# Attention scores by 32-row strip products, the mask added by GpSimd, and other head and end work in an eight-core transformer kernel

## The chip, the cores and the metric

The kernel runs on the eight cores of one Trainium2 chip, one batch element on each; the cores don't exchange data. Each core has TensorE (matrix products into the eight banks of PSUM), VectorE, ScalarE and GpSimd (element work; only GpSimd has no access to PSUM), and queues that start DMA transfers, here those of SyncE (SP) and ScalarE. The metric is the device time in microseconds of the slowest core. Rows of the trace are of core 5, the slowest of the profiled execution.

## What is computed

A chain of four layers over x of (8, 512, 512), of which the second is the large one:

```python
x = rotate_pairs(x, theta, phi)                       # L0: x0*ct + x1*st, x1*ct - x0*st, ...
emb = silu(sin_cos(timestep)) @ W_ada + b_ada         # L1
scale, shift = split(emb)
x = layernorm(x) * (1 + scale) + shift
q, k, v = x @ Wq + bq, x @ Wk + bk, x @ Wv + bv       # 16 heads of 32
scores = q @ k.T / sqrt(32) + attention_bias          # bias: (16, 512, 512) for each element
scores = where(mask, -inf, scores)
x = x + (softmax(scores) @ v) @ Wo + bo
h = layernorm(x) * g2 + beta2
x = x + gelu2(h @ W1 + b1) @ W2 + b2                  # 512 -> 2048 -> 512
x = adapter(x)                                        # L2: 512 -> 128 -> expert -> 512, layernorm
x = relu(x + dt * (-grad(A x) + 0.5 * grad2(B x)))    # L3: differences along rows and columns
```

## The kernel before

Each engine runs a list written out by hand; semaphores join them. Tokens lie in T = 4 tiles of 128, 16 heads in four groups of GH = 4. Attention goes through 64 units: unit u is one head of one tile of queries, four units (the heads of a group) are a step s, 16 steps in all (u = 4s + head, s = 4g + t). The common clock of all lists is the slot t; each engine's loop does in slot t what is due: TensorE the scores of unit t, the turn (four 128x128 transposes of the softmax numerators) of unit t - 3, and in every fourth slot the context product and the spread of the reciprocals of an earlier step. Between them, by slot, stand the projections of Q and K of later groups (`slot_project`: 12 products each in full), the values V in slots 1 to 4 (12 products each) and the output products with Wo (`slot_oa`).

Full-precision operands of the scores, projections and feed-forward are split in two parts, hi (rounded by ScalarE) and lo (the rest, by VectorE), and three products hi·hi, hi·lo, lo·hi stand for one. A head has 32 rows, so three products of 32 rows would do for a unit. The first eight units do so. For the later ones, DMA copies of 64 KB (`stack`, L357) put the three parts of a head under one another in `q_stack` and `k_stack`, 96 rows, and one product does the unit's scores (L895). SP issues most of these copies, ScalarE those of the first K.

The mask: for even units (and unit 1) TensorE adds it, with a bf16 product of the identity and `masked_add` into the same bank (L902). For the 31 units of `ON_POOL`, 3, 5, 7, ..., GpSimd adds it to the bias tile in SBUF (L437). VectorE's pass `bias_and_max` (L599) adds scores and bias and takes the maximum; ScalarE takes the exponent (L745); ScalarE (three heads) and VectorE (one, L608) copy the turned tiles out of PSUM.

Bias comes in 1 MB loads, one for each step, into a ring of SLOTS = 5 steps (`load_bias`, L323): the first five from SP, later ones from ScalarE's queue when a step has been turned.

PSUM: three banks of scores used in turn (`ps_s`), two for turns (`ps_p`), two for context and reciprocals (`ps_x`, one for every other step), one for projections (`ps_m`). `job_bank` (L331) says which bank a job uses; TensorE waits in `bank_free` until the bank's last job has been taken.

W1 of the feed-forward comes in four quarters of four tiles. VectorE casts each tile (`round_w1`, L639) from slots 14, 30, 43 and 53 on. The rest, raw less rounded (`rest_w1`, L354), is taken by GpSimd for quarters 0 and 3 and by VectorE for 1 and 2, one slot after the cast.

The head of the kernel: TensorE keeps busy with products of the identity (`keep_warm`, L970), adds `ada_row` through a one-row product, then W_ada's 16 (L978), turns x, and projects K and Q of group 0. VectorE standardises x (L516). Q of group 1 is projected in slot -1, K of group 1 in slot 0.

The end: of the last tile, GpSimd multiplies the two column grids by the field (L1225), VectorE makes the row fields dn and up (L1354) and the slope (L1361), TensorE joins them in three banks (L1515) with two groups of `keep_warm` products between (L1522), and ScalarE's Relu and the stores follow in the order `ENDS`.

## Time and profile before

| | us |
|---|---|
| median of 3 runs | 313.54 |
| lowest, highest | 304.98, 313.57 |
| the profiled execution, its own time | 304.98 |
| its span on the slowest core (core 5) | 303.2 |
| spans of all eight cores | 296.0 to 303.2 |
| mean granted TensorE clock of the cores | 0.977 to 0.987 |
| TensorE, VectorE, ScalarE, GpSimd busy on core 5 | 282.7, 217.6, 145.3, 96.5 |

The page and the trace come from one execution. A busy time is the time in which an engine had an instruction in work; TensorE's instructions overlap, so their single durations add up to more. "PEclk" is the clock granted to TensorE, 1.00 for 2.4 GHz and 0.50 for 1.2. The releaser of a wait is the one that came last by the profile, and "issue" means that the profile shows none. Weight loads are rows of their own (PEld).

### The profile page before, as it was taken

Reading aid. Unit: us, or ns where it says so; the run is one execution under the profiler, and the core shown is the slowest. Engines: PE = TensorE matmul, PEld = TensorE weight load, DVE = VectorE, ACT = ScalarE, POOL = GpSimd, SP = SyncE. Lnnn points to the kernel's source line nnn. Section 1 sums busy time; section 2 is a strip of 40 time slices with the busy share of each in tenths; the row PEclk is TensorE's granted clock in tenths of the full one; section 3 lists DMA queues with packets and bytes.
Section 4 is the critical chain, followed back from the end, with each engine's and each line's share of the span. In section 5 each row is a group of like instructions: output and inputs, shape, how many; then the busy total and the mean of one; then the engine's idle time right before and its main releaser. Section 6 shows DMA issues by size and latency. Waiting matters only on the chain. (4 is left out here: it accounts for less than half of the span.)

```text
span 303.2 us, 5253 instructions; the slowest of 8 cores (296.0 to 303.2 us)
## 1 busy us (share of the span) xinstructions
PE 282.7 (93%) x1911; PEld 210.4 (69%) x1911; DVE 217.6 (72%) x474; ACT 145.3 (48%) x295; POOL 96.5 (32%) x95
## 2 busy tenths in 40 slices
PE   7998999997799879997998999999999999998994
PEld 7757767675576657664666799888888878776451
DVE  4758596556566776589888872888874979696890
ACT  4428432387267846654878363566661312021202
POOL 1243649600683232324360220000000225526470
PEclk9799999999599979999999999999999999999999
DMA  6999999999989982993404003884308000110103
GB/s 141 367 278 284 305 291 198 220 209 293 300 224 276 307 222 85 304 307 117 179 3 138 5 1 105 208 305 148 140 6 305 0 2 6 30 39 0 36 0 138
DMA packets 25563, 49.45 MB, mean 163 GB/s; under 512 B 2857, under 2 KB 3381, under 8 KB 25410
## 3 DMA queue, kind: packets, MB, share of 16 engines
q1 hardware_dynamic: 19154, 36.80, 42.4%
q10 hardware_dynamic: 6384, 12.32, 14.3%
q8 instruction: 15, 0.25, 0.3%
q14 instruction: 10, 0.08, 0.1%
HBM read 41.74 MB, written 1.05 MB: 141 GB/s over the span
## 5 line engine op out<-in xcount | busy, mean ns | idle before, releaser
L599 DVE CUSTOM_DVE_ANT_0 at_probs<-shared,at_probs 128x512 f32<-128x512 f32 x64 | 43.8, 687 | 33.3 <-PE shared L902 26.7
L745 ACT ACTIVATE at_probs<-at_probs,at_neg_max 128x512 f32<-128x512 f32 x64 | 46.4, 724 | 30.4 <-DVE at_neg_max L599 30.1
L437 POOL TENSOR_TENSOR at_probs<-at_probs,at_masked_add 128x512 f32<-128x512 f32 x31 | 36.1, 1188 | 58.7 <-DMA at_probs<-in_fside_Bx16xSxS 58.7
L1512 PE MATMUL ff_acc<-weights,ff_act_hi 128*128 128x512 f32 x128 | 42.2, 411 | 0.0
L1058 PE MATMUL shared<-h_hi,weights 128*128 128x512 f32 (+1 forms) x152 | 41.0, 356 | 0.3 <-PEq L370 0.3
L912 PE MATMUL at_ps_p<-padded,at_probs 128*128 128x128 f32 x256 | 40.0, 280 | 0.6 <-ACT at_probs_t L754 0.6
L912 PEld LDWEIGHTS at_ps_p<-padded,at_probs 128*128 128x128 f32 x256 | 32.7, 145 | 10.1 <-issue 4.8
L754 ACT COPY at_probs_t<-at_ps_p 128x512 f32<-128x512 f32 x48 | 27.9, 581 | 20.3 <-PE at_ps_p L912 20.0
L897 PE MATMUL shared<-at_k_stack,at_q_stack 96*128 96x512 f32 x56 | 30.2, 540 | 7.1 <-issue 7.1
L1058 PEld LDWEIGHTS shared<-h_hi,weights 128*128 128x128 f32 x152 | 26.9, 188 | 4.6 <-issue 0.5
L1512 PEld LDWEIGHTS ff_acc<-weights,ff_act_hi 128*128 128x128 f32 x128 | 23.4, 188 | 6.2 <-issue 1.4
L1058 PE MATMUL shared<-h_lo,weights 128*128 128x512 f32 (+1 forms) x76 | 27.0, 356 | 0.0
L1512 PE MATMUL ff_acc<-weights,ff_act_lo 128*128 128x512 f32 x64 | 25.3, 395 | 0.0
L858 PE MATMUL at_ps_m<-weights 128*128 128x512 f32 x84 | 25.1, 425 | 0.0
L1208 POOL TENSOR_TENSOR x<-x,ff_rows 128x512 f32<-128x512 f32 x4 | 5.9, 1484 | 60.2 <-PE ff_ps_t L1473 60.2
L1420 ACT ACTIVATE ff_act<-shared,columns 128x512 f32<-128x512 f32 x16 | 11.1, 691 | 19.7 <-PE shared L1058 18.3
L897 PEld LDWEIGHTS shared<-at_k_stack,at_q_stack 96*128 96x128 f32 x56 | 10.8, 194 | 12.7 <-issue 11.0
L1282 DVE TENSOR_TENSOR ff_act_lo<-ff_act,ff_act_hi 128x512 fp32r<-128x512 f32 x16 | 11.0, 691 | 10.6 <-ACT ff_act_hi L1420 10.5
L928 PE MATMUL at_ps_x<-at_probs_t,at_v_sb 128*32 128x128 f32 x512 | 18.2, 285 | 0.0
L858 PE MATMUL at_ps_m<-at_wo,at_ctx_t 128*128 128x512 f32 x28 | 15.0, 617 | 2.7 <-DVE x L648 2.7
L858 PEld LDWEIGHTS at_ps_m<-weights 128*128 128x128 f32 x84 | 14.8, 194 | 3.1 <-issue 0.8
L858 PE MATMUL at_ps_x<-weights 128*128 128x512 f32 x60 | 15.6, 403 | 1.2 <-DVE weights L574 1.2
(229 smaller groups left out, 531.5 us busy)
## 6 DMA issues: line engine op xcount, KB each, us to landing
at_probs<-in_fside_Bx16xSxS ACTq DMA_DIRECT2D x11, 1024.0 KB, 10.0
raw<-in_L_cond_W SPq DMA_DIRECT2D x6, 1024.0 KB, 7.8
at_probs<-in_fside_Bx16xSxS SPq DMA_DIRECT2D x5, 1024.0 KB, 19.4
at_w_ada<-in_L_cond_W_ada SPq DMA_DIRECT2D x4, 512.0 KB, 9.9
ff_raw<-in_L_cond_W SPq DMA_DIRECT2D x2, 1024.0 KB, 5.8
at_q_stack<-at_q_hi SPq DMA_DIRECT2D x24, 64.0 KB, 8.4
at_k_stack<-at_k_hi SPq DMA_DIRECT2D x24, 64.0 KB, 7.1
x<-in_x SPq DMA_DIRECT2D x2, 512.0 KB, 6.9
```

Of the source, the lines that this page charges most:

```text
L437: g_.tensor_tensor(tile, tile, masked_add[:, s % T, :], ALU.add).then_inc(bias_masked, 1)
L599: v.tensor_tensor_reduce(tile, ps_s[u % SCORE_BANKS][:, :], tile, -1.0, 3.0e38, ALU.add, ALU.min, neg_max[s % 2][:, head:head + 1]).then_i ...
L745: nc.scalar.activation(tile, tile, ACT.Exp, scale=-1.0, bias=neg_max[s % 2][:, head:head + 1], accum_out=sums[s % 2][:, head:head + 1]).th ...
L754: nc.scalar.copy(probs_t[s % 2][:, head, :, :].rearrange("p t k -> p (t k)"), ps_p[u % 2][:, :]).then_inc(turned_taken[u % 2], 1)
L858: product = nc.tensor.matmul(job_bank(n)[:, :], lhs, rhs, start=(k == 0), stop=(k == len(products) - 1))
L897: product = nc.tensor.matmul(ps_s[u % SCORE_BANKS][:, :], lhs, rhs, start=(k == 0), stop=u in ON_POOL and k == len(products) - 1)
L912: last = nc.tensor.transpose(ps_p[u % 2][:, t * P:(t + 1) * P], probs[:, u % RING, t * P:(t + 1) * P], ident[:, :])
L928: last = nc.tensor.matmul(ps_ctx[s % 2][head * DH:(head + 1) * DH, :], v_sb[:, t, col:col + DH], probs_t[s % 2][:, head, t, :], start=(t = ...
L1058: last = nc.tensor.matmul(shared.banks[i % SCORE_BANKS][:, tokens], lhs, rhs, start=(k == 0 and tokens.start == 0), stop=(k == len(pairs) ...
L1282: v.tensor_tensor(acts[1][:, i, :], act32[:, i % 2, :], acts[0][:, i, :].bitcast(F32), ALU.subtract).then_inc(act_split, 1)
L1420: nc.scalar.activation(out, ps_f[i % 3][:, :], ACT.Gelu_apprx_sigmoid, bias=columns[:, COL_B1 + i:COL_B1 + i + 1]).then_inc(gelu_made, 1)
L1512: last = nc.tensor.matmul(acc[n % 2][:, :], lhs, rhs, start=(i == 0 and k == 0), stop=(i == FT - 1 and k == 2))
```

## The change

- Scores: `scores(s)` does a whole step at once, 12 products on the 32-row strips of `q_parts` and `k_parts`, the four heads in turn for each of the three pairs, into four banks, one for each head. It waits until all units of the step before have been passed. `scores_ready` is now one semaphore for each head. The stacks and their copies go; the parts of Q and K get two buffers.
- Mask: GpSimd adds it for units 4 to 63 (60 units); TensorE only for step 0.
- PSUM: the fourth score bank comes from the second `ps_x`. Contexts and reciprocals of all steps share one bank, so a step's context waits until the last one's has been taken; the jobs of Q, K and V of the first groups are dealt out anew over `ps_x` and `ps_m`.
- Bias ring of 8 steps, the first eight loaded by SP. The first quarter of W1 is loaded before bias 3; SP waits for the scaled residual before Wo and bias 5. Turn and copy come four slots after the scores, not three.
- W1: all rests on VectorE (`W1_ON_POOL` is empty).
- Head: 3 instead of 10 warm-up products before W_ada; `ones` and `ada_row` have 128 rows, zero but the first; x is standardised by ScalarE, with an offset that VectorE and GpSimd make; the scale row is signalled before the shift row. The residual's tiles are scaled in slots 0, 1, 2, 2.
- End: the last tile's column fields are multiplied by VectorE, from PSUM; 2 `keep_warm` products instead of 4 and 6; the order of the last stores is 1, 2, 3, 0.

The diff, cut to what the text speaks of:

```diff
-ENDS = (1, LAST, 2, 0)
+ENDS = (1, 2, LAST, 0)
...
-SLOTS = 5
+SLOTS = 8
 RING = SLOTS * GH
 SCORE_BANKS = 3
 
 
-TURN, TAKE, CONTEXT, TAKE_CTX = 3, 3, 9, 11
+TURN, TAKE, CONTEXT, TAKE_CTX = 4, 4, 9, 11
...
-W1_ON_POOL = (0, QUARTERS - 1)
-W1_AT, W1_LOADED = (14, 30, 43, 53), (8, 11, 14)
-W1_FIRST_REST = 23
-
-ON_POOL = range(3, UNITS, 2)
+W1_ON_POOL = ()
+W1_AT, W1_LOADED = (14, 30, 43, 53), (3, 6, 9)
+
+ON_POOL = range(GH, UNITS)
...
-WARM_UP, KEEP_WARM = (16, 10, 0, 0, 2, 2, 12), (4, 6)
+WARM_UP, KEEP_WARM = (16, 3, 0, 0, 2, 2, 12), 2
...
-        ps_s = shared.banks
+        ps_s = shared.banks + [bank("ps_s3")]
         ps_p = [bank(f"ps_p{i}") for i in range(2)]
 
-        ps_x = [bank(f"ps_x{i}") for i in range(2)]
-        ps_ctx, ps_recip = ([bank[:, n * P:(n + 1) * P] for bank in ps_x] for n in range(2))
+        ps_x = bank("ps_x")
+        ps_ctx, ps_recip = ([ps_x[:, n * P:(n + 1) * P] for n in pair] for pair in ((0, 1), (2, 3)))
...
-                return (ps_m, ps_p[0], ps_m, ps_p[1], ps_x[0], ps_p[0], ps_m, ps_x[1])[n - JOB_O[0]]
-            if n in (JOB_K0 + 1, JOB_K0 + 2):
-                return ps_x[JOB_K0 + 2 - n]
-            if n >= JOB_QK or n % 2 == 0:
+                return (ps_m, ps_p[0], ps_m, ps_p[1], ps_s[GH - 1], ps_p[0], ps_m, ps_x)[n - JOB_O[0]]
+            if n >= JOB_QK:
                 return ps_m
-            return ps_x[1] if n > JOB_K0 else ps_x[0]
+            return (ps_m, ps_x, ps_x, ps_m, ps_x, ps_m, ps_x, ps_m)[n - JOB_Q0]
...
-                for s in range(STEPS):
-                    if s < SLOTS:
-                        load_bias(sp, s)
-                    else:
-                        sp.wait_ge(probs_turned, GH * (s - SLOTS) + GH)
+                for s in range(SLOTS):
+                    load_bias(sp, s)
                     if s == 0:
                         sp.dma_start(rows[:, ROW_BV:ROW_BO + 1, :], a["attention_rows"][ROW_BV:ROW_BO + 1].partition_broadcast(P)).then_inc(rows_in, 16)
-                    for group, which, heads in STACK_AT.get(s, []):
-                        stack(sp, group, which, heads)
-                    if s in W1_LOADED:
-                        load_w1(W1_LOADED.index(s) + 1)
-                    if s == SLOTS - 1:
-                        stack(sp, 0, 0, range(GH))
+                    if s == 2:
                         load_w1(0)
-                        stack(sp, 1, 0, range(GH))
+                    if s == 4:
+                        sp.wait_ge(residual_scaled, T)
                         sp.dma_start(wo[:, :, :], by_tiles("L1_cond_Wo")).then_inc(wo_in, 16)
-                        stack(sp, 1, 1, range(GH))
+                    if s == 5:
                         sp.dma_start(shared.ids[:, :], a["expert_ids"].partition_broadcast(P)).then_inc(shared.expert_in, 16)
                         sp.dma_start(shared.experts[:, :, :], a["experts_t"]).then_inc(shared.expert_in, 16)
-                        sp.dma_start(rows[:, ROW_G2:ROW_BETA2 + 1, :], a["attention_rows"][ROW_G2:ROW_BETA2 + 1].partition_broadcast(P)).then_inc(norm_rows_in, 16)
+                sp.dma_start(rows[:, ROW_G2:ROW_BETA2 + 1, :], a["attention_rows"][ROW_G2:ROW_BETA2 + 1].partition_broadcast(P)).then_inc(norm_rows_in, 16)
+                for q, s in enumerate(W1_LOADED, 1):
+                    sp.wait_ge(probs_turned, GH * (s + 1))
+                    load_w1(q)
...
+                    pool.wait_ge(rstd_made, t + 1)
+                    pool.wait_ge(means_negated, t + 1)
+                    g_.tensor_tensor(offset[:, t:t + 1], minus_mean[:, t:t + 1], rstd[:, t:t + 1], ALU.mult).then_inc(offset_made, 1)
...
                 for u in ON_POOL:
-                    if u == W1_FIRST_REST:
-                        rest_w1(pool, nc.gpsimd, 0)
                     masked(u)
-                rest_w1(pool, nc.gpsimd, QUARTERS - 1)
...
+                        dve.wait_ge(stats_made, 2 * t + 2)
+                        v.tensor_scalar(minus_mean[:, t:t + 1], moments[:, t, 0:1], -1.0, None, ALU.mult).then_inc(means_negated, 1)
...
-                    if t < HX:
-                        for i in range(t * HX, (t + 1) * HX):
+                    if t < LAST:
+                        for i in range(t, T if t == LAST - 1 else t + 1):
...
+                for t in range(T):
+                    act.wait_ge(offset_made, t + 1)
+                    nc.scalar.activation(x1[:, t, :], x1[:, t, :], ACT.Identity, scale=rstd[:, t:t + 1], bias=offset[:, t:t + 1]).then_inc(x_ready, 1)
...
-                def scores(u):
-                    s, head = u // GH, u % GH
+                def scores(s):
                     g, t = s // T, s % T
-                    if u == 0:
+                    if s == 0:
                         pe.wait_ge(mask_made, 1)
                         pe.wait_ge(consts, 1)
-                        pe.wait_ge(job_taken, JOB_K0 + 1)
-                    if u == UNSTACKED or g and u % (T * GH) == 0:
-                        for which in range(2):
-                            stacks_landed(pe, g, which)
-                    if u >= SCORE_BANKS:
-                        pe.wait_ge(scores_biased, u - SCORE_BANKS + 1)
-                    if u < UNSTACKED:
-                        rows_of = slice(head * DH, (head + 1) * DH)
-                        products = three([part[rows_of, t * P:(t + 1) * P] for part in q_parts(0)],
-                                         [part[rows_of, :] for part in k_parts(0)])
-                    else:
-                        products = [(q_stack[g % 2][:KR, head, t * P:(t + 1) * P], k_stack[g % 2][:KR, head, :])]
-                    for k, (lhs, rhs) in enumerate(products):
-                        product = nc.tensor.matmul(ps_s[u % SCORE_BANKS][:, :], lhs, rhs, start=(k == 0),
-                                                   stop=u in ON_POOL and k == len(products) - 1)
-                    if u in ON_POOL:
-                        product.then_inc(scores_ready, 1)
-                        return
-                    nc.tensor.matmul(ps_s[u % SCORE_BANKS][:, :], ident_bf[:, :], masked_add[:, t, :],
-                                     start=False, stop=True).then_inc(scores_ready, 1)
+                    if t == 0:
+                        pe.wait_ge(job_taken, job_k(g) + 1)
+                    if s:
+                        pe.wait_ge(scores_biased, GH * s)
+                    for k, (i, j) in enumerate(((0, 0), (0, 1), (1, 0))):
+                        for head in range(GH):
+                            rows_of, alone = slice(head * DH, (head + 1) * DH), GH * s + head in ON_POOL
+                            product = nc.tensor.matmul(ps_s[head][:, :], q_parts(g)[i][rows_of, t * P:(t + 1) * P], k_parts(g)[j][rows_of, :],
+                                                       start=(k == 0), stop=alone and k == 2)
+                            if alone and k == 2:
+                                product.then_inc(scores_ready[head], 1)
+                    for head in range(GH):
+                        if GH * s + head not in ON_POOL:
+                            nc.tensor.matmul(ps_s[head][:, :], ident_bf[:, :], masked_add[:, t, :],
+                                             start=False, stop=True).then_inc(scores_ready[head], 1)
...
-                    if s >= 2:
-                        pe.wait_ge(ctx_taken, s - 1)
+                    if s:
+                        pe.wait_ge(ctx_taken, s)
...
-                    if n == LAST:
-                        pool.wait_ge(cols_read, 1)
-                    elif n:
+                    if n and n < LAST:
                         pool.wait_ge(cols_added, n)
-                    for u in range(2):
+                    for u in range(2 if n < LAST else 0):
...
+                    if n == LAST:
+                        dve.wait_ge(cols_read, 1)
+                        for u in range(2):
+                            v.tensor_tensor(cols[:, u, 1:D + 1], by_col[:, t, u, :], f, ALU.mult).then_inc(cols_made, 1)
...
-                def keep_warm(n):
-
-                    for _ in range(KEEP_WARM[n]):
+                def keep_warm():
+
+                    for _ in range(KEEP_WARM):
...
-                keep_warm(0)
+                keep_warm()
...
-                keep_warm(1)
```

## Rows read from the trace of the kernel before

**Rows 1.** The page, busy us, share of the span and instructions.

```profile
PE 282.7 (93%) x1911; PEld 210.4 (69%) x1911; DVE 217.6 (72%) x474; ACT 145.3 (48%) x295; POOL 96.5 (32%) x95
```

**Rows 2.** Busy time by windows cut at step boundaries of attention, core 5.

```profile
core 5: us, PE busy (x) PEld busy (x) DVE busy (x) ACT busy (x) POOL busy (x), PEclk, DMA share, GB/s
62.08:68.77 6.69, 6.69 (x73) 5.14 (x72) 3.72 (x13) 5.46 (x15) 0.00 (x0) 1.00 1.04 213
68.77:87.99 19.22, 15.07 (x141) 11.35 (x140) 11.09 (x32) 10.19 (x27) 9.35 (x8) 0.82 0.97 278
87.99:100.52 12.53, 11.87 (x135) 8.68 (x134) 8.70 (x28) 9.87 (x27) 4.77 (x5) 1.00 0.97 270
100.52:117.92 17.40, 14.46 (x141) 10.98 (x140) 12.53 (x36) 10.30 (x27) 7.02 (x6) 0.90 0.69 196
117.92:132.64 14.72, 13.93 (x136) 8.91 (x135) 9.54 (x31) 10.37 (x27) 2.28 (x2) 1.00 0.94 276
132.64:143.12 10.48, 9.41 (x109) 6.25 (x107) 10.48 (x22) 4.89 (x12) 5.24 (x4) 1.00 0.56 165
143.12:166.00 22.88, 20.39 (x221) 14.04 (x217) 19.45 (x62) 18.79 (x48) 7.39 (x6) 1.00 0.36 122
sum 103.92, PE 91.82 PEld 65.35 DVE 75.50 ACT 69.88 POOL 36.05; mean PE 13.12 PEld 9.34 DVE 10.79 ACT 9.98 POOL 5.15
```

**Rows 3.** Waits, 60 to 100 us: us in total, times, longest us.

```profile
PE shared L897 <- issue: 4.2, 1, 4.2
```

**Rows 4.** Instructions in time order: start us, us, engine; a context load group.

```profile
118.92 0.81 PEld L928 LDWEIGHTS at_ps_x<-at_probs_t,at_v_sb 128*32 128x32 f32 x32 [0.17 <-issue]
```

**Rows 5.** The same view: weight loads, strips at 52 us, three products at 180 us.

```profile
52.48 0.18 PEld L897 LDWEIGHTS shared<-at_first_k_hi,at_first_q_hi 32*128 32x128 f32 x1 [0.35 <-issue]
...
180.61 0.19 PEld L1058 LDWEIGHTS shared<-h_lo,weights 128*128 128x128 f32 x1
...
180.95 0.19 PEld L1058 LDWEIGHTS shared<-h_lo,weights 128*128 128x128 f32 x1
```

**Rows 6.** The same view: GpSimd masks, ScalarE exponents, VectorE passes and a cast.

```profile
47.90 10.12 POOL L437 TENSOR_TENSOR at_probs<-at_probs,at_masked_add 128x512 f32<-128x512 f32 x9
...
53.80 0.69 DVE L599 CUSTOM_DVE_ANT_0 at_probs<-shared,at_probs 128x512 f32<-128x512 f32 x1 [0.52 <-PE shared L902]
...
62.05 0.72 ACT L745 ACTIVATE at_probs<-at_probs,at_neg_max 128x512 f32<-128x512 f32 x1
...
62.82 0.72 ACT L745 ACTIVATE at_probs<-at_probs,at_neg_max 128x512 f32<-128x512 f32 x1
...
90.77 0.68 DVE L599 CUSTOM_DVE_ANT_0 at_probs<-shared,at_probs 128x512 f32<-128x512 f32 x1
...
91.38 0.68 DVE L599 CUSTOM_DVE_ANT_0 at_probs<-shared,at_probs 128x512 f32<-128x512 f32 x1
...
111.27 0.41 DVE L639 CAST weights<-raw 128x512 fp32r<-128x512 f32 x1
```

**Rows 7.** The same view, 138 to 142 us: GpSimd and VectorE together.

```profile
138.72 2.72 POOL L437 TENSOR_TENSOR at_probs<-at_probs,at_masked_add 128x512 f32<-128x512 f32 x2 [1.71 <-DMA at_probs<-in_fside_Bx16xSxS]
...
139.03 1.40 DVE L354 TENSOR_TENSOR weights<-raw,weights 128x512 fp32r<-128x512 f32 x1
...
140.35 1.37 DVE L639 CAST weights<-raw 128x512 fp32r<-128x512 f32 x1
```

**Rows 8.** The same view, the head of the kernel.

```profile
10.01 3.99 PE L970 MATMUL at_ps_x<-padded 128*128 128x128 f32 x20
13.79 7.22 PE L978 MATMUL at_ps_p<-at_w_ada,at_silu 128*128 128x512 f32 x16
...
32.66 3.81 PE L858 MATMUL at_ps_x<-weights 128*128 128x512 f32 x16
...
34.50 0.75 DVE L557 SCALAR_TENSOR_TENSOR at_first_k_lo<-at_ps_x,columns,at_first_k_hi 128x512 fp32r<-128x512 f32 x1
```

**Rows 9.** The same view, the end of the kernel.

```profile
288.57 1.40 DVE L1354 SCALAR_TENSOR_TENSOR ff_by_row<-ff_by_row,ff_half_dt,ff_ps_u 128x512 f32<-128x512 f32 x2
...
290.46 1.60 PE L1522 MATMUL ff_ps_t<-padded 128*128 128x128 f32 x12
...
291.30 1.72 DVE L1361 TENSOR_TENSOR ff_mix_grid<-ff_q 128x512 f32<-128x512 f32 x1
```

More of the change, by code:

```diff
@@ L977, in cond_rows @@
                     for c, out in enumerate((scale_row, shift_row)):
[L978 to L979 removed]
+                        product = nc.tensor.matmul(out[:, :], lhs, rhs[:, c * D:(c + 1) * D], start=start, stop=stop)
+                        if stop:
+                            product.then_inc(cond_made, 1)
                 pe.wait_ge(ones_made, 2)
```

93 lines of the change are left out of this document (31 added, 62 removed).

## The prediction

> **What bounds the kernel now.** I read the page's busy times first [rows 1]: TensorE, at 93% of the span, is the engine in front, and from about 180 us on (the feed-forward, which the change leaves alone) it never pauses. The stage to look at is attention from VectorE's pass of unit 8 (62.08 us) to the end of unit 63 (166.0). I cut it at step boundaries [rows 2]: 103.9 us for 14 steps of four units, 7.4 each, TensorE busy for 91.8, VectorE 75.5, ScalarE 69.9, GpSimd 36.1. The reader is to see how unlike the pieces are. Units 12 to 19 took 19.2 us, with TensorE idle for 4.1 of them and a mean granted clock of 0.82; units 28 to 35 took 17.4, 2.9 idle, at 0.90; the last 16 units took 22.9, or 5.7 a step. The waits give the reason of the first two: TensorE once stood 4.2 us in front of a score product with no engine named [rows 3]. Units 16 and 32 are the first to need the stacks of groups 1 and 2, and those 64 KB copies are queued behind megabyte loads. After each gap the clock is low for a while. So DMA lies behind the slowest steps, and TensorE's own work behind the others.
>
> **TensorE's part of the change.** A 512-column product with its weight load costs 0.233 us (16 in 3.81, [rows 8]), a turn of 128 columns about 0.11, context with spread about 1.25 a step. Before, four units cost four scores and, on the mean, two masks: 6 x 0.233 = 1.4. After, they cost 12 products on 32-row strips, the heads taken in turn, so that neighbours stand on different strips. Do these overlap? The context products, on four column strips, load 32 in 0.81 us, 0.025 each [rows 4]: strips do work side by side. What need not shrink is the loading of 128 columns of weights: of 256-column products three take 0.34, 0.113 each, and there the loads set the pace [rows 5]. I take 12 x 0.113 = 1.36 us. The bounds are 12 x 0.233 = 2.8 (no overlap) and 3 x 0.233 = 0.7 (full); the loads' row is of the same weights' width, so it is the nearest. Going into strips leaves a load gap of 0.35 [rows 5], now once a step: 1.7 in all. So TensorE's time for a step does not fall: 1.7 + 16 x 0.11 for turns + 1.25 = 4.75, plus 0.233 for each projection product and 2 x 0.43 for each output product ([rows 8]: 16 full-precision halves in 7.2).
>
> The Trainium skill ("TensorE: Matmul & The Clock Gate", Measured speedup vs the span model) gives 3.07 times for four row strips at 512 columns. By it the twelve take 12 x 0.233 / 3.07 = 0.91, an estimate from that page, and each step that TensorE bounds would be 0.45 shorter. It carries nothing of my sum.
>
> **A new wait.** The four score banks are filled in one burst, and the burst waits until VectorE has passed the whole step before. Head 0 is ready only with the ninth product, so VectorE stands about 1.4 us behind each step's last pass, less 0.3 of small work; its copies, its rests and, through them, ScalarE are queued behind that. Its own step is four passes at 0.61 [rows 6], a 0.60 copy and 0.4 of small ones, 3.45; with 1.1 for the burst and 0.5 for the turn that it copies, 5.1. ScalarE needs four exponents at 0.77, three copies, a small copy and a DMA issue, 5.5 [rows 6]. A step with nothing else is then 5.6.
>
> **VectorE and GpSimd.** All 16 tiles of W1 now have their rest taken on VectorE, 0.60 beside the 0.34 that a cast adds; eight are new. GpSimd masks 60 units, not 31, at 1.12 each (nine in 10.12, [rows 6]): 68 us. It starts when the residual is done, at about 53 us, and works nearly without pause until about 130. [rows 7] show what that does. With two masks running, VectorE's rest took 1.40 and the cast behind it 1.37; the cast at 111.27, with GpSimd idle, took 0.41. So these wait for the running mask, and between two of them the next mask gets in. Passes and copies, with one input in PSUM, stay at 0.69 under the nine masks. A tile costs 2.7 rather than 0.94 then. Of the four W1 windows (units 14 to 18, 30 to 34, 43 to 47, 53 to 57) the first two fall into GpSimd's busy time; the third, from about 133 us, comes just after it.
>
> **The steps, after (and before, [rows 2]).** Units 8 to 11, nine projection products: 4.75 + 2.1 = 6.9 (6.7). Units 12 to 19: 3.9 for units 12 and 13; then 1.5, 3.2, 3.8, 3.8, 1.7 and 0.9 (a 0.61 pass, up to 2.6 for a tile whose wait the pass shortens, 0.6 at units 16 and 17 for small ones or a copy), 18.9 (19.2): the stack gap gone, the lock in its place. Units 20 to 27: 6.0 + 6.9 = 12.9 (12.5). Units 28 to 35, as 12 to 19 with a rest of Q more: 19.5 (17.4). Units 36 to 43, with two and three output products: 6.5 + 7.3 = 13.8 (14.7). Units 44 to 47, VectorE with an undisturbed window: 8.3 (10.5). Units 48 to 63: 6.5 + 7.0 + 6.6 + 5.6 = 25.7 (22.9). Sum 106.0 against 103.9. I add 2 for TensorE's low clock while it waits in the two locked windows, less than [rows 2] show for such stretches before. +4.1.
>
> **Stacks and bias slots.** The stack copies leave the queues; that is worth the gaps counted above. At the 270 to 278 GB/s of [rows 2] a bias megabyte takes 3.8 us against 5.6 a step, and eight slots are far ahead, so after unit 8 no mask waits for DMA. If that cover were gone, a step would cost what units 44 to 47 cost before. SP now waits for the scaled residual, at about 51 us, ahead of Wo and of bias 5; neither is needed before 68. ScalarE's queue loses the stacks of K, 12 issues in the first units, which lie under its idle time. Nothing.
>
> **Up to unit 8.** K of group 0 and Q of group 1 now share bank ps_x. In the 16 products from 32.66 on the last 12 are Q's and begin at about 33.6; now they wait until VectorE has taken K's rest, 34.50 + 0.75 [rows 8]: +1.8 with the hand-over. In exchange the first eight units, each with three strip products, half of them with a mask, and two switches amid projections and values, are two bursts. By queue: the last pass of step 0, behind the four residual tiles and two rests, ends 13.8 us after the first score; V3 and the copy of unit 1 put unit 7 at 22.1 and unit 8 at 23.6. Before it was 62.08 less 36.4, where the 16 products end: 25.7. -2.1.
>
> **Head.** Fourteen of the 20 warm-up instructions go; the 20 took 3.99, 0.2 each and so at the half clock, where those of the tail take 0.12 [rows 8, 9]. The rows of W_ada can start at 11 us instead of 13.6, but at 0.86 each while the clock is low. If it rises at 14.3, 12.4 of 16 are left for 5.3 us: 19.6 instead of 20.4, and x's turns, the rounding and K follow. Standardising on ScalarE and GpSimd's longer chain lie under these rows; uncovered they would be some 2 us. -0.85.
>
> **Tail.** Twenty keep-warm instructions become four. The twelve end at 291.9, while dn, the first half of the 1.40 at 288.57, was there at 289.3 [rows 9]; 16 x 0.12 = 1.9 less in TensorE's chain. The last slope (1.72 where 0.7 is plain, ending at 293.0) stood behind GpSimd's instructions. After, VectorE multiplies the two columns itself, +1.2, and GpSimd is done by 290.8, so the slope comes at 292.2, ahead of TensorE at about 293.9. The store order follows the tiles' order of completion. -1.9.
>
> **The sum.** The profiled execution itself took 304.98 (span 303.2): 304.98 - 0.85 + 1.8 - 2.1 + 4.1 - 1.9 = 306.0. The median of the three shown, 313.54, lies 8.6 above it; my time stands beside the 304.98. About 2%, 6 us, is what a measurement can tell from no change.
>
> **Rivals.**
> 1. The lock bites little, because GpSimd has pauses in the first two windows or VectorE gets in first. For: the rest waits only for what a pass leaves of a mask. Against: 60 masks. Units 12 to 19 then fall to TensorE's 13, 28 to 35 to 14, and the 2 us go: 306.0 - 5.9 - 5.5 - 2 = 292.6, some 294 with VectorE's own waits. Chance 0.22.
> 2. The other side: strips do not overlap. 2.8 a burst is +1.44 on the ten steps outside the windows: 320. It decides from +0.5 a burst on, 311. The column strips speak against it. 0.13.
> 3. The burst makes TensorE, VectorE and ScalarE wait in turn, 0.5 more in each of 14 steps: 313. For: reckoned as above, TensorE's work in the old steps is some 8% under their times. 0.15.
> 4. Weight loads of different strips overlap too, 0.9 a burst: ten steps by 0.45, 301.5. The context loads, 0.025 for 32 columns, are no faster per column than 0.113 for 128, which speaks against it. The skill's figure above gives this time. 0.10.
> 5. My forecast, alone 300 to 312: 0.40.
> Faster by over 2%: rival 1, and 0.08 from the low ends of 4 and 5: 0.30. Slower: 0.13, 0.12 of rival 3 and 0.05 of mine: 0.30. Within: 0.40. The range 293 to 318 leaves out most of rival 2 and the low end of 1. That the change does not do what it says I leave aside: the products and queues are written out.
>
> **What would show it.** Right: twelve strip loads in about 1.4 us; rests and casts over 1 us in the first two windows, near 0.7 and 0.4 in the last; GpSimd busy without pause to 130 us; no gap at units 16 and 32; a stall at Q of group 1; slope products about 1.9 earlier. Wrong: a burst of 2.8, plain steps above 6.2, undisturbed rests, or masks that VectorE waits for.

## The result, and the profile after

The changed kernel took **324.64 us** (median of 12 runs), the kernel before beside it 305.33 (median of 12). In some executions, among them this profiled one (cores 2, 3, 6 and 7) and nearly all of e5 to e12, part of the cores ran at a lowered clock; so the ratios leave such executions out where enough others remain (not for e9 to e12, whose ratios come out too high by it), I read the changed kernel on cores 0, 1, 4 and 5, and the table of experiments, whose medians are over all executions, also has the median span of the cores with a mean clock over 0.92. The ratio is 1.059, 95% interval 1.0513 to 1.0668. It is slower, and 324.64 lies above my range of 293 to 318. The profiled execution took 335.4. The page's busy line and clock line (core 3, the slowest), and the list of cores (span, mean granted clock):

```profile
PE 286.4 (86%) x1964; PEld 212.6 (64%) x1964; DVE 251.0 (75%) x485; ACT 148.8 (45%) x299; POOL 119.4 (36%) x118
...
PEclk9986678865558868877889999999999999999999
```

```profile
core 0: 311.0 us, clock 0.960
core 1: 316.0 us, clock 0.932
...
core 4: 304.4 us, clock 0.954
core 5: 317.4 us, clock 0.929
```

Against [rows 1], VectorE is busy for 33 us more on core 3 (251.0 against 217.6), 27 more on core 5 (244.9) and 16 more on core 4 (234.0), though it was given only eight more rests and two small multiplications, about 6 us. And four cores that do the same work, at a mean clock of 0.93 to 0.96, take 304 to 317 us: something strikes some of them and not others. Its place is seen in the instructions in time order; on core 5, after the pass of unit 12:

```profile
53.12 40.15 POOL L402 TENSOR_TENSOR at_probs<-at_probs,at_masked_add 128x512 f32<-128x512 f32 x36
...
69.43 0.69 DVE L559 CUSTOM_DVE_ANT_0 at_probs<-shared,at_probs 128x512 f32<-128x512 f32 x1 [2.37 <-PE shared L853]
...
70.05 23.24 DVE L585 TENSOR_TENSOR at_recip<-at_recip,at_spoilt 128x4 f32<-128x4 f32 x1
...
93.34 0.65 PE L893 MATMUL at_ps_x<-padded,at_recip 128*32 128x128 f32 x8 [21.20 <-DVE at_recip L585]
...
94.00 0.72 ACT L705 ACTIVATE at_probs<-at_probs,at_neg_max 128x512 f32<-128x512 f32 x1 [22.10 <-DVE at_neg_max L559]
```

The join of two 128x4 tiles, an operation of 0.16 us, took 23.24. It ends at 93.29, and GpSimd's 36 masks, 1.12 us each without a pause, end at 93.27. TensorE waits 21.20 us for the join and ScalarE 22.10 for the pass queued behind it. So the join waited through 21 masks. What ends the stall is that GpSimd runs dry: the ring has eight steps, its next bias can only be loaded once VectorE moves. On all seven cores with a long join it ended within 0.03 us of the end of GpSimd's unbroken run. The page shows the same group for core 3, 16 joins:

```profile
L585 DVE TENSOR_TENSOR at_recip<-at_recip,at_spoilt 128x4 f32<-128x4 f32 x16 | 30.5, 1906 | 0.0
```

The longest join was 25.5 us on core 3, 25.4 on 7, 23.3 on 1, 23.2 on 5, 21.7 on 2 and 6, 11.4 on 0 and 1.1 on 4. Before, none was over 1.43 us on any core. The windows of core 5 (columns as in [rows 2]) show what lies behind the stall, and those of core 4 what the change costs without it:

```profile
69.40:93.30 23.90, 2.74 (x44) 2.12 (x43) 23.87 (x5) 1.88 (x4) 23.87 (x22) 0.61 0.41 126
93.30:98.60 5.30, 4.22 (x29) 2.71 (x30) 4.71 (x15) 3.55 (x9) 0.00 (x0) 0.50 0.13 7
98.60:108.20 9.60, 8.56 (x81) 6.40 (x82) 8.00 (x18) 5.26 (x13) 5.60 (x4) 0.83 0.31 108
```

```profile
62.90:69.40 6.50, 6.50 (x80) 4.76 (x79) 5.54 (x14) 4.70 (x13) 6.50 (x7) 1.00 0.94 273
69.40:89.10 19.70, 14.96 (x152) 11.13 (x153) 18.91 (x36) 11.02 (x28) 19.70 (x16) 0.82 0.76 261
89.10:101.30 12.20, 12.19 (x146) 9.25 (x147) 9.16 (x27) 9.73 (x25) 12.20 (x12) 0.87 0.74 256
101.30:122.50 21.20, 14.64 (x152) 10.54 (x153) 19.72 (x36) 10.96 (x26) 20.99 (x17) 0.85 0.33 107
122.50:137.40 14.90, 14.83 (x147) 9.62 (x147) 9.99 (x30) 9.62 (x24) 4.52 (x4) 0.87 0.34 130
137.40:145.20 7.80, 6.18 (x77) 3.91 (x73) 7.55 (x21) 5.01 (x13) 0.00 (x0) 1.00 0.01 3
145.20:166.60 21.40, 19.72 (x270) 13.69 (x267) 20.13 (x64) 17.07 (x43) 0.00 (x0) 1.00 0.30 100
```

On core 5 TensorE is busy for 2.74 of 23.90 us, and comes back at half clock, 0.50. From unit 8 to the first product of the feed-forward core 5 took 134.2 us and core 4 120.3. The difference, 13.9, is the 23 of the stall less what comes back: with the masks up to unit 39 already made, units 16 to 63 took 80.9 us on core 5 and 88.8 on core 4. The kernel before took 112.2 us from unit 8 to that product on core 4 and 118.4 on core 5, so core 4 lost about 8 us there although no long wait struck it.

### The profile page after: what moved, and what is told of

It reads as the page before. It is cut to its first block and busy times, and to the rows that moved or that the text cites. A ratio compares the mean times of both kernels' runs of the same rounds, so it can differ in the third digit from the quotient of the medians.

```text
span 333.6 us, 5298 instructions; the slowest of 8 cores (304.4 to 333.6 us)
## 1 busy us (share of the span) xinstructions
PE 286.4 (86%) x1964; PEld 212.6 (64%) x1964; DVE 251.0 (75%) x485; ACT 148.8 (45%) x299; POOL 119.4 (36%) x118
## 5 line engine op out<-in xcount | busy, mean ns | idle before, releaser
L402 POOL TENSOR_TENSOR at_probs<-at_probs,at_masked_add 128x512 f32<-128x512 f32 x60 | 70.2, 1200 | 31.9 <-DMA at_probs<-in_fside_Bx16xSxS 31.8
L559 DVE CUSTOM_DVE_ANT_0 at_probs<-shared,at_probs 128x512 f32<-128x512 f32 x48 | 32.8, 683 | 22.0 <-PE shared L853 15.4
L869 PEld LDWEIGHTS at_ps_p<-padded,at_probs 128*128 128x128 f32 x256 | 34.1, 158 | 19.1 <-issue 12.6
L869 PE MATMUL at_ps_p<-padded,at_probs 128*128 128x128 f32 x256 | 44.2, 314 | 1.2 <-DVE at_probs_t L568 1.0
L714 ACT COPY at_probs_t<-at_ps_p 128x512 f32<-128x512 f32 x48 | 27.9, 583 | 19.5 <-PE at_ps_p L869 19.3
L821 PE MATMUL at_ps_m<-weights 128*128 128x512 f32 x96 | 33.6, 490 | 0.0
L585 DVE TENSOR_TENSOR at_recip<-at_recip,at_spoilt 128x4 f32<-128x4 f32 x16 | 30.5, 1906 | 0.0
L893 PE MATMUL at_ps_x<-padded,at_recip 128*32 128x128 f32 x128 | 7.2, 302 | 22.8 <-DVE at_recip L585 22.8
L821 PEld LDWEIGHTS at_ps_m<-weights 128*128 128x128 f32 x96 | 21.5, 241 | 4.5 <-issue 1.3
L394 POOL TENSOR_TENSOR rstd<-moments,eps 128x1 f32<-128x1 f32 x8 | 1.8, 220 | 57.7 <-DVE moments L617 45.5
L885 PE MATMUL at_ps_x<-at_probs_t,at_v_sb 128*32 128x128 f32 x512 | 20.4, 309 | 0.0
L821 PE MATMUL at_ps_x<-weights 128*128 128x512 f32 x48 | 16.5, 489 | 3.6 <-DVE weights L534 2.1
L1237 DVE TENSOR_TENSOR ff_act_lo<-ff_act,ff_act_hi 128x512 fp32r<-128x512 f32 x16 | 11.0, 691 | 11.5 <-ACT ff_act_hi L1379 11.4
## 6 DMA issues: line engine op xcount, KB each, us to landing
at_probs_t<-in_L_cond_Wk SPq DMA_DIRECT2D x1, 1024.0 KB, 13.8
```

What stands on the lines that cost most here:

```text
L402: g_.tensor_tensor(tile, tile, masked_add[:, s % T, :], ALU.add).then_inc(bias_masked, 1)
L559: v.tensor_tensor_reduce(tile, ps_s[head][:, :], tile, -1.0, 3.0e38, ALU.add, ALU.min, neg_max[s % 2][:, head:head + 1]).then_inc(scores_b ...
L585: v.tensor_tensor(recip[s % 2][:, :], recip[s % 2][:, :], spoilt[s % 2][:, :], ALU.add).then_inc(recip_ready, 1)
L714: nc.scalar.copy(probs_t[s % 2][:, head, :, :].rearrange("p t k -> p (t k)"), ps_p[u % 2][:, :]).then_inc(turned_taken[u % 2], 1)
L821: product = nc.tensor.matmul(job_bank(n)[:, :], lhs, rhs, start=(k == 0), stop=(k == len(products) - 1))
L869: last = nc.tensor.transpose(ps_p[u % 2][:, t * P:(t + 1) * P], probs[:, u % RING, t * P:(t + 1) * P], ident[:, :])
```

## The experiments

The runs were made in four groups (e1 to e4, e5 to e8, e9 to e12, e13 and e14), each on another chip, with the kernel before beside each. From e5 to e12 the last column is what can be compared; for e5 to e8 there is no ratio.

| run | what | us, median | ratio, 95% | span, clock over 0.92 |
|---|---|---|---|---|
| before, by group | | 305.3 (beside the change), 305.8, 315.0, 314.9, 306.7 | 1 | 299.7, 299.5, 299.6, 301.8 (the four groups) |
| after | | 324.64 | 1.059 (1.0513 to 1.0668) | 311.1 |
| e1 | after, GpSimd at most 8 units ahead | 308.85 | 1.012 (1.0073 to 1.0167) | 303.6 |
| e2 | after, join in four one-column instructions | 326.55 | 1.0693 (1.0604 to 1.0781) | 317.3 |
| e3 | after, GpSimd masks every other unit | 301.11 | 0.984 (0.9747 to 0.9935) | 296.0 |
| e4 | before, GpSimd masks all units | 311.19 | 1.0196 (1.0093 to 1.0298) | 306.8 |
| e5 | after, at most 16 units ahead | 321.27 | | 307.7 |
| e6 | after, without the small two | 324.51 | | 310.5 |
| e7 | e3, strip products by head | 311.77 | | 296.1 |
| e8 | after, all masks on TensorE | 316.19 | | 297.3 |
| e9 | e3, K of group 0 in another bank | 310.56 | 1.020 (1.0150 to 1.0249) | 295.2 |
| e10 | e9, strip products by head | 310.74 | 1.0196 (1.0033 to 1.0360) | 294.9 |
| e11 | masks around the W1 windows, with e9's bank and e1's bound | 307.82 | 1.012 (1.0007 to 1.0233) | 292.7 |
| e12 | e9, eight rests back on GpSimd | 310.06 | 1.0146 (1.0043 to 1.0248) | 293.5 |
| e13 | e11 again | 298.34 | 0.9728 (0.9663 to 0.9793) | 293.8 |
| e14 | e3 again, beside e13 | 303.58 | 0.9815 (0.9741 to 0.9889) | 297.8 |

With 2% as the bar, the change and e2 are slower than the kernel before, e13 is the one kernel that is faster, e1 is the same, and the other ratios are unclear.

**Is it the unbroken run of masks? (e1, e5)**

```
 def masked(u):
+    if u >= LEAD:                                  # 8 in e1, 16 in e5
+        pool.wait_ge(scores_biased, u - LEAD + 1)
     bias_seen(pool, s)
```

> The changed kernel, with GpSimd held back: the mask of unit u waits until VectorE has passed unit u - 8. No work is left out or added. Theory (starvation): what cost the time is one small VectorE instruction with two operands in SBUF, the join of two 128x4 tiles, that took 23.24 us on core 5 while GpSimd ran 25 masks without a pause, because GpSimd had up to eight steps of bias ready. Held at eight units, GpSimd comes to a stop after at most 8 x 1.12 = 9 us and in the normal course after one or two masks, so no join takes over 3 us, and the slowest core comes to what core 4 of the changed kernel (no join over 1.1 us) shows: 304 us, 301 to 308. Rival (load: 68 us of masks on the shared memory and the low clock slow every step, wherever they stand): the time stays above 315.

> The changed kernel with GpSimd held back 16 units behind VectorE's passes rather than 8 (the mask of unit u waits for the pass of unit u - 16). Theory (the small VectorE instruction is shut out for as long as GpSimd finds masks to add): around unit 12 GpSimd has reached about unit 16 to 19 and may go on to unit 28, so one join takes 8 to 14 us, between the 2.2 of lead 8 and the 23 without a limit; the time comes between 308.9 and 320: 311 to 317. Rival (the length of the run does not matter, only whether it is limited at all): as with lead 8, joins under 3 us and 308 to 310.

With the same work and only a bound on how far GpSimd may run ahead, the time falls from 324.6 to 308.85. The joins as an instruction group by tile (min/median/max in ns), e1 on core 4 and on core 2, then e5 on core 4:

```profile
L587 DVE TENSOR_TENSOR at_recip<-at_recip,at_spoilt x16: 151/156/2148, 63.1 to 170.5; 128x4 f32<-128x4 f32 x16
L587 DVE TENSOR_TENSOR at_recip<-at_recip,at_spoilt x16: 150/157/3637, 64.1 to 171.8; 128x4 f32<-128x4 f32 x16
```

```profile
L587 DVE TENSOR_TENSOR at_recip<-at_recip,at_spoilt x16: 150/157/12505, 63.6 to 178.1; 128x4 f32<-128x4 f32 x16
```

At most 3.6 us at eight units (1.0 to 3.6 by core), 12.5 at sixteen, 25.5 without a limit: the stall grows with the run that GpSimd has before it, and so do the spans in the last column, 303.6, 307.7 and 311.1. At sixteen it struck five cores (8.4 to 12.5 us); on the other three no join was over 1.1. The slowest core of e5 at a clock over 0.92 came to 314.1, inside the 311 to 317, though its median is 321.27. Both rivals fell: load (e1), and that it matters only whether there is a limit (e5). The time of e1 was 0.9 above my 301 to 308, and on three cores a join passed my 3 us. (The text of e1 has 25 masks in the join of core 5; it is 21.)

**Which instructions are shut out? (e2, e6)**

```
-v.tensor_tensor(recip[..], recip[..], spoilt[..], ALU.add).then_inc(recip_ready, 1)
+for head in range(GH):
+    v.tensor_scalar(recip[.., column], recip[.., column], spoilt[.., column], None, ALU.add)...
```

> The changed kernel, with the join done by four instructions of one column each, every one with one tensor operand and the other as a per-partition scalar, so that no VectorE instruction of a step has two tensor operands in SBUF (the W1 rests aside). GpSimd may still run eight steps ahead. Theory (two tensor operands in SBUF are what is starved): the four take about 0.1 us each, no stall near step 2 or 3, 304 us, 300 to 308; the W1 rests, which begin at unit 14, may then be what stalls once, which would give 308 to 318. Rival (any small VectorE instruction that reads and writes SBUF is starved by an unbroken run of masks): one of the four takes about 20 us and the time stays at 318 to 324.

e6 drops `join_spoilt` and `spoil` instead; the reciprocal releases TensorE.

> The changed kernel without two small VectorE instructions of every step: the 128x4 tile that marks rows without a finite score, and its join to the reciprocals, are left out (that part of the computation is missing). GpSimd is not limited. Theory (whatever form next needs the shared access is shut out instead): with the small two gone, VectorE goes on past unit 12 until the first cast or rest of W1, from unit 14 on, and that one takes what is left of GpSimd's run, 12 to 20 us; 314 to 322. Rival (only the tiny 128x4 instructions are shut out, large ones get their turn): no instruction over 3 us, and about 304, as core 4 of the changed kernel.

The view by tile, e2 on core 5 and e6 on core 0:

```profile
L587 DVE TENSOR_SCALAR at_recip<-at_recip,at_spoilt x64: 196/204/214, 62.3 to 186.9; 128x1 f32<-128x1 f32 x64
L574 DVE TENSOR_SCALAR at_spoilt<-at_neg_max x16: 158/160/24265, 55.1 to 182.8; 128x4 f32<-128x4 f32 x16
```

```profile
L599 DVE CAST weights<-raw x16: 412/418/21914, 71.0 to 167.3; 128x512 fp32r<-128x512 f32 x16
```

In e2 the join is free, and the very next instruction, the 128x4 tensor_scalar, is held for 24.27 us. It was so on all eight cores, for 6.5 to 24.3 us. My theory, that two tensor operands are what matters, was too narrow and my 300 to 308 a miss; the rival missed too, since none of the four column instructions was held. In e6 both small ones are gone and the first cast of W1 takes 21.91 us on core 0, 18.8 to 20.0 on three others, and 6.7 to 8.6 on the rest, and the time was 324.51, over my 314 to 322. So the place is taken by whatever comes next of these forms: two tensors in SBUF, or one 128x4 or 128x512 tensor copied or scaled from SBUF to SBUF. Never long were the passes and copies with an operand in PSUM, the 128x4 reciprocal (176 ns at most on core 5) and the one-column instructions (215 at most on any core of e2).

**Which part of the change brings it? (e3, e4, e8)**

```
-ON_POOL = range(GH, UNITS)
+ON_POOL = range(GH + 1, UNITS, 2)     # e3; () in e8; in e4, on the kernel before: range(3, UNITS)
```

> The changed kernel, with GpSimd adding the mask in every other unit only (30 of them) and TensorE in the others, 0.233 us each, two a step. Theory (starvation lasts as long as the run of masks that is ready): GpSimd keeps up with the bias loads from 53 us on, so a run holds only the masks of one or two landed steps; joins up to 5 us, no 20 us stall; +0.47 us of TensorE a step from core 4's 304.4 where TensorE bounds (eight or nine steps): 304 to 309. Rival (run is set by the eight slots): half of 23, 11 us, joins of about 11 us and 310 to 316.

> The kernel before, with one part of the change alone: GpSimd adds the mask in all units from 3 on (61, not 31). TensorE does 30 products fewer, 7 us. The ring is five slots, not eight, and eight rests of W1 stand among the masks. Theory (starvation by the length of the run): a run is at most what five slots leave, 12 to 16 masks, so joins of up to 14 us can come, but the loads behind the stack copies are late in the first steps, so that GpSimd mostly waits for them: joins of 1 to 6 us, and 296 to 306. Rival (masks on GpSimd cost by their load alone): 310 or more with no join over 3 us.

> The changed kernel with all masks added by TensorE, four products a step, and none by GpSimd: the extreme on the other side. No VectorE instruction meets a mask on GpSimd: casts 0.41, rests 0.68, joins 0.16. TensorE has 0.47 us a step more than with half of the masks (301.1). Theory (masks on GpSimd cost through VectorE's blocked instructions, on TensorE 0.233 each): twelve TensorE-bound steps by 0.47 are +5.6, less 0.9 for each of some six blocked instructions: 299 to 306. Rival (TensorE's masks are hidden): 296 or less.

With GpSimd back at every other unit, all the rest of the change gives 0.984 (e3) and 0.9815 (e14): strips, head and end together are a gain, of under 2% by the middle of both intervals. That beats my 304 to 309 and the rival's 310 to 316. No join was over 1.2 us on any core. In e3 GpSimd waits for bias loads 31.5 us on core 0 in attention, which breaks its runs: none on cores 0 and 4 has more than ten masks. The waits there:

```profile
POOL at_probs L402 <- DMA at_probs<-in_fside_Bx16xSxS: 31.5, 8, 9.8
```

The masks alone, put on the kernel before (e4), cost 2% (1.0093 to 1.0298) although they take 7 us of products off TensorE. On seven of eight cores one join at 62 to 65 us took 4.2 to 4.3 us, on the eighth 3.0, and one later join of core 1 took 5.9. On core 4 it ended at 66.44, with GpSimd's run of 17 masks at 66.42. Core 5:

```profile
L625 DVE TENSOR_TENSOR at_recip<-at_recip,at_spoilt x16: 146/154/4196, 64.1 to 171.2; 128x4 f32<-128x4 f32 x16
```

The casts add to it: a core's 16 took 14.6 us in sum rather than 10.5, means of the eight. I had expected 296 to 306 for e4. e8, no mask on GpSimd, has cores of 297.3 beside 296.0 and 297.8 for half: a mask on TensorE costs about what it saves in blocked instructions of VectorE. Its one execution with all cores over 0.92 took 302.07, within my 299 to 306.

**The strips (e7, e10)**

```
-for k, (i, j) in enumerate(((0, 0), (0, 1), (1, 0))):
-    for head in range(GH):
+for head in range(GH):
+    for k, (i, j) in enumerate(((0, 0), (0, 1), (1, 0))):
```

> The changed kernel with GpSimd's masks in every other unit (301.1 us), and the twelve strip products of a step ordered by head, so that three neighbours stand on the same 32 rows, rather than by part, where neighbours stand on different rows. Same products. If strips side by side overlap (the burst took 0.90 us with the parts outermost) and the same strip does not, a burst takes 12 x 0.233 = 2.8 and 1.9 more a step in all steps that TensorE bounds, some 12 of 16: 318 to 326, less what VectorE gains by having head 0 after three products. Rival (the 32-row products are short in themselves, whatever their order): a burst stays at 0.9 to 1.4 and the time at 299 to 304.

> As the run before it in this call, with the strip products ordered by head. With that order alone the burst still took 1.0 us (four strips start within 0.04 us of each other, 145.10 to 145.14) and the steps kept 6.3 us, so the order should not matter: the same time within 1 us. If head 0 ready some 0.3 us earlier frees VectorE, up to 0.3 us in each of the 16 steps: 3 us less at most.

The burst of a step, parts outermost (changed kernel, core 4), then heads outermost (e7, core 4); "shared" is heads 0 to 2, "ps_s" head 3:

```profile
40.78 0.50 PE L853 MATMUL shared<-at_k_hi,at_q_hi 32*128 32x512 f32 x3
...
40.79 0.49 PE L853 MATMUL at_ps_s<-at_k_hi,at_q_hi 32*128 32x512 f32 x1
...
41.12 0.40 PE L853 MATMUL shared<-at_k_lo,at_q_hi 32*128 32x512 f32 x3
...
41.36 0.38 PE L853 MATMUL at_ps_s<-at_k_hi,at_q_lo 32*128 32x512 f32 x1
```

```profile
145.10 0.51 PE L853 MATMUL shared<-at_k_hi,at_q_hi 32*128 32x512 f32 x3 [0.43 <-DVE at_neg_max L559]
145.14 0.49 PE L853 MATMUL at_ps_s<-at_k_hi,at_q_hi 32*128 32x512 f32 x1
...
145.71 0.39 PE L853 MATMUL at_ps_s<-at_k_hi,at_q_lo 32*128 32x512 f32 x1
```

Twelve products take 0.96 and 1.00 us. Ordered by head, head 3's first product is issued tenth and still starts 0.04 us after head 0's: by these starts each strip works through its own products, whatever order they are issued in. The forecast of 318 to 326 missed; the cores over 0.92 are at 296.1 as in e3, and 294.9 beside 295.2 in e10 and e9, the same within 1 us as forecast. So e7 did not make a burst without overlap, and what one would cost was not measured.

**The bank of K (e9), the rests (e12)**

```
-return (ps_m, ps_x, ps_x, ps_m, ...)[n - JOB_Q0]
+return (ps_m, ps_s[GH - 1], ps_x, ps_m, ...)[n - JOB_Q0]
```

> The changed kernel with GpSimd's masks in every other unit (301.1 us), and K of group 0 filled in the fourth score bank, which is idle then, rather than in the bank that Q of group 1 needs. Theory: TensorE's wait of 1.56 us in front of Q of group 1 (36.67 to 38.23) goes, and everything behind it comes 1.5 us earlier: 299 to 300. Rival (values and the first passes set the pace there, so that the wait is hidden): no change beside 301.

TensorE in time order, the changed kernel on core 4 and e9 on core 1:

```profile
35.15 1.08 PE L821 MATMUL at_ps_x<-weights 128*128 128x512 f32 x4
...
37.80 3.06 PE L821 MATMUL at_ps_x<-weights 128*128 128x512 f32 x12 [1.56 <-DVE at_k_lo L517]
```

```profile
35.49 1.07 PE L821 MATMUL at_ps_s<-weights 128*128 128x512 f32 x4
36.39 2.88 PE L821 MATMUL at_ps_x<-weights 128*128 128x512 f32 x12
```

The wait of 1.56 us is gone. Each group of runs had another chip, so the gain is read against the kernel before in the same group: by the last column e9 lies 4.3 us below it, e3 3.7 and e14 4.1. The bank gains 0.2 to 0.6 us by that, not the 1.5 of the theory; the time of 310.56 can't be set beside its 299 to 300.

> The first run of this call, with the rests of the first and the last quarter of W1 on GpSimd again, as in the kernel before. It prices the part of the change that moves eight rests to VectorE. VectorE has 8 x 0.6 = 4.8 us less to do in two windows, GpSimd eight operations of 1.2 more. Theory (TensorE bounds these steps once no long wait is there): the same time within 1.5 us as the first run. Rival (VectorE bounds them): 2 to 4 us less.

e12 (`W1_ON_POOL = (0, QUARTERS - 1)`, with the rests at their old place among the masks) has 293.5 beside e9's 295.2 in the same group, 310.06 beside 310.56: eight rests on VectorE cost 0.5 to 1.7 us, between the two theories.

**The rest of the loss (e11, e13)**

```
-ON_POOL = range(GH, UNITS)
+ON_POOL = [u for u in range(GH, UNITS) if not any(at <= u - 8 < at + DT + 1 for at in W1_AT)]
```

with e1's bound of eight units and e9's bank.

> GpSimd masks 42 units, held at eight units ahead, and TensorE the other 22: those whose mask would be made while VectorE casts and rests W1 (its four windows from units 14, 30, 43 and 53 on). K of group 0 in the fourth score bank. Theory (the 8 us between all masks held back, 308.9, and half of them, 301.1, are casts and rests that wait 0.9 us each for a mask): casts come back to 0.41 and rests to 0.68, TensorE has 12 masks fewer than with half of them on GpSimd: 296 to 300. Rival (the masks hold the passes back in another way, by their lag behind the passes that release them): 302 to 308.

> The kernel with GpSimd's masks around the W1 windows once more, since in its first runs most executions had cores at a clock of 0.89. On its cores at a clock over 0.97 the spans were 289.8 to 295.6, against 294.6 to 300.7 with masks in every other unit and 296.0 to 303.2 for the kernel before. Theory: where no core is held down, the time is 295 to 299, and below that of the kernel beside it in this call by 3 to 6; the ratio to the kernel before 0.965 to 0.98. Rival (the difference of the cores is chance of the DMA's order): 299 to 302, as that kernel.

> The changed kernel with GpSimd's masks in every other unit once more, beside the one above: 299 to 302, ratio 0.975 to 0.99 to the kernel before.

e1 still lay 8 us above e3. Its casts and rests, core 5, and those of e13, core 0:

```profile
L601 DVE CAST weights<-raw x16: 412/1358/1390, 72.5 to 154.5; 128x512 fp32r<-128x512 f32 x16
L334 DVE TENSOR_TENSOR weights<-raw,weights x16: 677/682/1605, 74.5 to 156.0; 128x512 fp32r<-128x512 f32 x16
```

```profile
L601 DVE CAST weights<-raw x16: 417/422/425, 75.2 to 148.2; 128x512 fp32r<-128x512 f32 x16
L334 DVE TENSOR_TENSOR weights<-raw,weights x16: 677/685/695, 76.4 to 149.7; 128x512 fp32r<-128x512 f32 x16
```

In e1 each pass releases a mask, and the cast behind the pass waits for it: 1358 ns against 422. With the 18 masks that would fall beside the windows moved to TensorE only one cast on the eight cores is over 429 ns (1227, core 4), and the time is 298.34, 2.7% below the kernel before. It beats both kernels, and time and ratio are where e13's theory had them; e14 came to 303.58, over its 302, with its ratio inside the forecast. (e11, the same kernel as e13, has 307.82 for a forecast of 296 to 300, and lies 6.9 below the kernel before by the last column, e13 8.0.) The bound of eight units still leaves joins of up to 4.6 us; core 3 of e13:

```profile
L587 DVE TENSOR_TENSOR at_recip<-at_recip,at_spoilt x16: 152/157/4609, 60.9 to 157.6; 128x4 f32<-128x4 f32 x16
```

Against e14 in the same group it gains 4.0 us by the last column, and 2.5 by the medians of the executions that enter the ratios (298.34 and 300.79), less than the 3 to 6 forecast. The cleared casts are a small part of that: e14's casts have medians of 416 to 422 ns, and casts, rests, joins and the 128x4 tensor_scalar together took 27.5 us a core there and 26.4 in e13, means of the eight. An estimate of the rest: 12 masks fewer on TensorE at 0.233 are 2.8, and e9's bank is 0.2 to 0.6. Moving masks away from the casts is what separates e13 from e1, not from e14.

## Why the prediction was wrong

**The step that failed** is the wait behind GpSimd: "these wait for the running mask, and between two of them the next mask gets in", which I made 2.7 us for a W1 tile and 0.6 for the small instructions of units 16 and 17. The collision was rightly named and GpSimd's unbroken work from 53 us on was forecast. But I took the end of the running mask for the end of the wait, since [rows 7] showed nothing longer, and [rows 7] had two masks in a run. A run of 36 is another case: the wait lasted 21 masks. With the run bounded the loss shrank (e1, e5). The Trainium skill ("SBUF — State Buffer", Who interferes with whom) says that whichever of the two issues first gets the port pair that they share for its whole instruction, and the other is fully blocked. The trace agrees that a running mask blocks VectorE, and its 23.24 us show that the loser may go on losing when that mask ends.

The place failed too: I gave VectorE's small instructions to a hidden sum and looked for the price at W1 only. The stall fell on one of 0.16 us that stands in every step.

**Without the stall the terms come out near, in part by luck.** Core 4 had no join over 1.1 us. Its pieces beside my forecast, from the windows above:

| units | forecast | core 4 |
|---|---|---|
| 8 to 11 | 6.9 | 6.5 |
| 12 to 19 | 18.9 | 19.7 |
| 20 to 27 | 12.9 | 12.2 |
| 28 to 35 | 19.5 | 21.2 |
| 36 to 43 | 13.8 | 14.9 |
| 44 to 47 | 8.3 | 7.8 |
| 48 to 63 | 25.7 | 21.4 |
| sum | 106.0, with 2 for the clock 108 | 103.7 |

The first two windows are the slow ones as forecast, and the low clock is there (0.82 and 0.85). The casts and rests, core 4 in time order:

```profile
73.77 1.22 DVE L599 CAST weights<-raw 128x512 fp32r<-128x512 f32 x1
...
76.47 1.38 DVE L599 CAST weights<-raw 128x512 fp32r<-128x512 f32 x1
...
78.88 1.66 DVE L334 TENSOR_TENSOR weights<-raw,weights 128x512 fp32r<-128x512 f32 x1
```

Over 1 us, as I had put it, and GpSimd's unbroken run ended at 122.3, its last four masks at 132.6, where I had 130. The last 16 units seem 4.3 us better than forecast, but 1.3 of that only moved: from the end of unit 63 to the first product of the feed-forward core 4 took 16.6 us, and the kernel before 15.3, since the turns now run four units behind, not three. Core 4's span, 304.4, stands beside the 304.2 that my 306.0 means as a span. The agreement flatters the forecast. I started from core 5, which before took 103.2 us from unit 8 to the end of unit 63, the seven others 93.1 to 96.9. Core 4 is the fastest of the changed kernel, and its own span before was 298.6: it lost 5.8 us where I had +1.0. Units 12 to 19 took 19.2 us before on core 5, but 16.5 on core 4 and 12.8 on core 0; TensorE's longest wait for a stack was 4.2 on core 5 and 2.0 to 3.4 on the others. So the locked window came out near my 18.9, but against those cores it is a loss of 3 to 7 us, not the gain of 0.3 in my sum. And the slowest core counts.

**The burst** was mis-sized: I took 1.36 us, weight loads in turn, and it took 0.96; in the lines above the products of four strips start within 0.01 us of each other. Rival 4 was right in its cause. Its gain, 0.4 us a step by my own sum, was not measured by itself. [rows 5] are of loads that follow each other over all rows, and I used them for four strips. The 0.91 that I worked out from the Trainium skill ("TensorE: Matmul & The Clock Gate", Measured speedup vs the span model) is the nearer one.

**Up to unit 8**: forecast -1.15 (head, Q's wait, first units). Q's wait was 1.56 where I had 1.8. The pass of unit 8 came at 62.4, 62.5, 62.9 and 62.0 us on cores 0, 1, 4 and 5, and before at 65.5, 65.2, 63.8 and 62.1: 1.7 earlier on the mean. The sign is right and the size is 0.5 off on the mean, but core 5, from which I forecast, gained nothing (62.08 and 62.04); the head's own -0.85 can't be told from it.

**Tail**: right in size. A copy of the last tile, the keep-warm products and the slope, core 4:

```profile
290.49 0.58 ACT L1397 COPY x<-ff_ps_u 128x512 f32<-128x512 f32 x1 [4.67 <-DVE ff_ps_u L1299]
...
291.52 0.61 PE L1481 MATMUL ff_ps_t<-padded 128*128 128x128 f32 x4
...
294.67 0.69 DVE L1320 TENSOR_TENSOR ff_mix_grid<-ff_q 128x512 f32<-128x512 f32 x1
```

The first of these before, on core 5:

```profile
287.28 0.59 ACT L1438 COPY x<-ff_ps_u 128x512 f32<-128x512 f32 x1 [4.56 <-DVE ff_ps_u L1344]
```

From this copy to the end of the span it is 13.9 us; before, on core 5, from 287.28 to 303.2, 15.9. That is -2.0 for a forecast of -1.9, and the slope product is back at 0.69 from the 1.72 of [rows 9].

**The rivals.** Rival 1 (the lock bites little) is false: the loss was 19 us, and a bound on how far GpSimd runs ahead (e1) left 3 of them. Rival 2 gives 320, near the measured time, by a mechanism that isn't there: the strips overlap. Rival 3, engines waiting in turn, isn't needed: on core 4 units 20 to 23 took 5.8 us for my 6.0, and the three steps from unit 48 on 5.9, 6.3 and 5.9 for my 6.5, 7.0 and 6.6. The case that came was none of my five, though the chance for slower, 0.30, had been put elsewhere, on the burst.

## What to carry to other kernels

Where GpSimd works on SBUF in a long loop, price VectorE's SBUF-to-SBUF instructions of the forms below by the length of GpSimd's unbroken run and not by one of its instructions, and look at the smallest ones first: a 0.16 us operation that everything waits for is the worst to lose. A faster supply (eight slots, no copies in the queue) can make this: before, GpSimd waited 47.8 us for bias loads in attention (core 2, ten times), and the longest join was 1.1 us there. If work is given to GpSimd, bound how far it runs ahead (324.6 to 308.85 us here), keep it out of the stretches in which VectorE casts (to 298.34, with fewer masks on GpSimd), and look at more than the slowest core of one profile before you call its gaps typical.

## What the runs showed of the hardware that I had not expected

- A VectorE instruction that needs what GpSimd holds isn't served in turn. It waited for 21 masks (23.24 us), and was freed when GpSimd stopped for want of data. It does not always lose: on core 4 of the changed kernel 56 masks ran in 67.80 us, 1.21 each rather than 1.12, and no instruction of VectorE took over 1.66 us, so it got in each time after the running mask. What decides this was not found. Core 4:

```profile
54.49 67.80 POOL L402 TENSOR_TENSOR at_probs<-at_probs,at_masked_add 128x512 f32<-128x512 f32 x56
```

- The form matters and the size hardly: 128x4 with two tensors (up to 25.5 us), 128x4 tensor_scalar (24.3) and 128x512 cast (21.9) were shut out; the 128x4 reciprocal (176 ns at most), one-column tensor_scalar (215) and the passes and copies with an operand in PSUM (0.69 us) were not.
- Products on four row strips run side by side in both issue orders tried: twelve of 512 columns in 0.96 to 1.00 us, where one full product takes 0.233.
